# Recommender tower on one core: the loads and lookups of the opening reordered, one-hots of small-table lookups placed among the products

## The diff under test

The small tables come as one array of 128 rows (three of them zeros) in a single load, and the ids are broadcast to 128 partitions in place of 125. The first ids and the first part of W2 are issued ahead of the tables. VectorE makes the one-hots of tile 0 before it splits the tables, and those of tile 1 right after, into the `pairs[1]` buffer; TensorE looks both tiles up among the 26 sums, after sums 15 and 20 (before: tile 0 alone, after 16 and 18). ScalarE converts the ids of tile 0 before its first copy, and those of tile 1 before it copies sum 8 out of the ring (`IDS_FIRST` is 8; before, the ids of tile 0 were converted at 4). From tile 1 on, the 18 one-hot operations of a tile two ahead stand one by one between the products of a tile's second half, and the large product is in four pieces; before, the 18 operations of the next tile stood together ahead of the transpose.

```diff
@@ loads (SyncE's queue)
             sp.dma_start(vecs[:, :], vectors).then_inc(vecs_loaded, 16)
-            sp.dma_start(small_rows[:, 0:SMALL_BLOCKS8 * EMB].rearrange("p (f r) -> p f r", f=N8),
-                         rows8.rearrange("f (p a) k -> p f (a k)", a=PER8)).then_inc(small_rows_loaded, 16)
-            sp.dma_start(small_rows[:, SMALL_BLOCKS8 * EMB:SMALL_CHUNKS * EMB].rearrange("p (f r) -> p f r", f=N10),
-                         rows10.rearrange("f (p a) k -> p f (a k)", a=PER10)).then_inc(small_rows_loaded, 16)
+            load_ids(0)
             load_w2(0)
-            load_ids(0)
+            sp.dma_start(small_rows, rows_small).then_inc(small_rows_loaded, 16)
             for n in range(1, len(W2_PARTS) - 1):
                 load_w2(n)
...
             sp.dma_start(top2[:, :, :], w_top2.rearrange("(m p) n -> p m n", p=P)).then_inc(small_loaded, 16)
+            for k in (1, 2):
+
+                sp.wait_ge(ids_half_ready, k)
+                load_ids(k)
 
             sp.wait_ge(top_split, 2 * SPLITS - 1)
...
-            for k in (1, 2, 3):
-
-                sp.wait_ge(ids_half_ready, k)
-                load_ids(k)
+
+            sp.wait_ge(ids_half_ready, 3)
+            load_ids(3)
@@ VectorE, a tile
-            def product_tile(i, q, look=True):
-
-                if look:
-                    find_rows(i, q, 1, (q + 1) % 2)
+            def product_tile(i, q, look=True, find=True, late_look=False):
...
+                    if find and h == 1:
+                        await_ids(i, q, 2)
                     for d in range(NA):
...
+                        if find and h == 1:
+                            find_eight(i, q, 2, q % 2, d)
-                    nc.vector.tensor_tensor(
-                        dst[:, :, FIRST:FIRST + CROSS].rearrange("p t (a b) -> p t a b", b=NB_),
...
+                    for n in range(PIECES):
+                        at = slice(HALF // PIECES * n, HALF // PIECES * (n + 1))
+                        nc.vector.tensor_tensor(
+                            dst[:, at, FIRST:FIRST + CROSS].rearrange("p t (a b) -> p t a b", b=NB_),
...
+                        if find and h == 1:
+                            for a in range(PER10 * n // PIECES, PER10 * (n + 1) // PIECES):
+                                find_ten(i, q, 2, q % 2, a)
+                if look and late_look:
+                    add_parts(i, q, 1, (q + 1) % 2, 1)
@@ VectorE, the order of the opening
-            split_small()
             dve.wait_ge(row_of_ready, 1)
             find_rows(0, 0, 0, 0, first_onehots)
+            split_small()
+            find_rows(0, 1, 0, 1, second_onehots)
             split_dense()
+            split_top()
+            for k in range(2):
+                for group in range(2):
+                    add_parts(0, k, 0, k, group, (acc_first, acc_second)[group][k])
             set_ones(0)
-            split_top()
-            for group in range(2):
-                add_parts(0, 0, 0, 0, group, (acc_first, acc_second)[group][0])
             make_wide1((A0, B0))
...
-            product_tile(0, 0, look=False)
+            product_tile(0, 0, look=False, find=False)
             make_wide1((C0,))
             make_wide2()
 
             dve.wait_ge(wide_own, OWN_COPIES)
-            find_rows(0, 1, 0, 1)
-            for group in range(2):
-                add_parts(0, 1, 0, 1, group)
-            product_tile(0, 1, look=False)
             find_rows(0, 2, 0, 0)
-            for group in range(2):
-                add_parts(0, 2, 0, 0, group)
+            product_tile(0, 1, late_look=True)
@@ TensorE
-                if j in (LOOK_FIRST8, LOOK_FIRST10):
-                    look_up_first(int(j == LOOK_FIRST10))
+                if j in LOOK_EARLY:
+                    look_up_early(LOOK_EARLY.index(j), 0)
+                    look_up_early(LOOK_EARLY.index(j), 1)
...
-                look_up(0, 1, 0, 0)
+                look_up(0, 2, 0, 0)
                 sum_cross(0, 0)
-                look_up(0, 1, 0, 1)
                 sum_pairs(0, 0)
...
-                look_up(0, 2, 0, 0)
-                sum_triples(0, 1, 0, TRIPLES_FIRST)
-                look_up(0, 2, 0, 1)
-                sum_triples(0, 1, TRIPLES_FIRST, FIELDS)
-                look_up(0, 3, 0, 0)
+                    if n == LOOK8_AFTER:
+                        look_up(0, 2, 0, 1)
+                    if n == BANKS_PER_TILE - 2:
+                        look_up(0, 3, 0, 0)
+                sum_triples(0, 1, 0, FIELDS)
                 look_up(0, 3, 0, 1)
@@ ScalarE, the opening
+            convert_ids(0, 0, 0)
             for j in range(FIELDS):
                 if j == IDS_FIRST:
-                    convert_ids(0, 0, 0)
+                    convert_ids(0, 1, 0)
```

More of the change, by code:

```diff
@@ L47 @@
 A0, B0, C0 = 0, 8, 17
-assert NB_ == NC
+assert NB_ == NC and NA == 8
 OFF_BC = [2 * sum(NB_ - x for x in range(d)) for d in range(NB_)]
@@ L104, with build @@
 VECTORS = 2 + (TOP1 + 2 * TOP2) // P
-def build(nc, dense_ctx, ids, tables, w_top1, w_top2, w1, w2, vectors, ids_small, rows8, rows10, out):
+def build(nc, dense_ctx, ids, tables, w_top1, w_top2, w1, w2, vectors, ids_small, rows_small, out):
     ctx = ExitStack()
@@ L140, in build @@
         first_onehots = onehots_in(trip1[:, :, :].rearrange("p j n -> p (j n)"), 0)
+        second_onehots = onehots_in(pairs[1].rearrange("p t c -> p (t c)"), 0)
         later_onehots = onehots_in(sums_flat, 0)
         small_parts = sb("small_parts", [SMALL_PARTS, SMALL_CHUNKS, SPLITS, EMB], BF16)
-        ids_int = sb("ids_int", [SMALL_PARTS, NSMALL * P], mybir.dt.int32)
+        ids_int = sb("ids_int", [P, NSMALL * P], mybir.dt.int32)
         ids_half = [sb(f"ids_half{i}", [SMALL_PARTS, NSMALL * P], F16) for i in range(2)]
         early = pairs[0].rearrange("p t c -> p (t c)")
-        small_rows = early[0:SMALL_PARTS, 0:SMALL_CHUNKS * EMB]
+        small_rows = early[:, 0:SMALL_CHUNKS * EMB]
         dense_rows = early[:, SMALL_CHUNKS * EMB:SMALL_CHUNKS * EMB + TILES * DENSE].rearrange(
@@ L274, in build @@
         SMALL_LOADS = 3
-        LOOK_FIRST8, LOOK_FIRST10 = 16, 18
-        IDS_FIRST = 4
+        LOOK_EARLY = (15, 20)
+        IDS_FIRST = 8
         OWN_COPIES = 2 * (NA + NB_ + NC)
-        HALF_STEPS = G + 1 + NB_ + NA + 1
+        PIECES = 4
+        HALF_STEPS = G + 1 + NB_ + NA + PIECES
         def pair_column(l0, d):
@@ L315, in load_ids @@
             def load_ids(k):
-                sp.dma_start(ids_int[:, :], ids_small[k:k + 1, :].broadcast_to([SMALL_PARTS, NSMALL * P])
+                sp.dma_start(ids_int[:, :], ids_small[k:k + 1, :].broadcast_to([P, NSMALL * P])
                              ).then_inc(ids_int_loaded, 16)
@@ L522, in split_small @@
             def split_small():
-                dve.wait_ge(small_rows_loaded, 32)
-                left = small_rows.rearrange("p (x k) -> p x k", k=EMB)
+                dve.wait_ge(small_rows_loaded, 16)
+                left = small_rows[0:SMALL_PARTS].rearrange("p (x k) -> p x k", k=EMB)
                 for n in range(SPLITS):
@@ L559, in split_top, with await_ids, find_eight, find_ten @@
                         dve.wait_ge(top_split, 2 * b + 2)
+            def await_ids(i, q, more):
+                dve.wait_ge(ids_half_ready, through(i, q, 1, more + 1))
+            def find_eight(i, q, more, buf, a, onehots=later_onehots):
+                if a == 0:
+                    wait_for(dve, look_done, through(i, q, 2, 2 * more - 1))
+                nc.vector.tensor_scalar(
+                    onehots[0][:, a].rearrange("p f n -> p (f n)"), ids_half[buf][:, 0:N8 * P],
+                    row_of[0:SMALL_PARTS, a:a + 1], None, ALU.is_equal).then_inc(onehot_ready, 1)
+            def find_ten(i, q, more, buf, a, onehots=later_onehots):
+                if a == 0:
+                    wait_for(dve, look_done, through(i, q, 2, 2 * more))
+                nc.vector.tensor_scalar(
+                    onehots[1][:, a].rearrange("p f n -> p (f n)"), ids_half[buf][:, N8 * P:NSMALL * P],
+                    row_of[0:SMALL_PARTS, PER8 + a:PER8 + a + 1], None, ALU.is_equal).then_inc(onehot_ready, 1)
             def find_rows(i, q, more, buf, onehots=later_onehots):
-                dve.wait_ge(ids_half_ready, through(i, q, 1, more + 1))
+                await_ids(i, q, more)
                 for a in range(PER8):
[L566 to L571, removed]
-                for a in range(PER10):
[L573 to L578, removed]
+                    find_eight(i, q, more, buf, a, onehots)
+                for a in range(PER10):
+                    find_ten(i, q, more, buf, a, onehots)
             def add_parts(i, q, more, buf, group, acc=acc_look):
@@ L603, in product_tile @@
                 dve.sem_inc(rows_free, 1)
-                if look:
+                if look and not late_look:
                     add_parts(i, q, 1, (q + 1) % 2, 0)
@@ L607, in product_tile @@
                     if look and h == 1:
```

(52 more changed lines are left out.)

## The program it belongs to

```python
e  = stack([tbl_f[ids[:, f]] for f in range(26)], axis=1)      # 2048 x 26 x 32
x1 = einsum('bik,bjk,hij->bhk', e,  e, W1) + b1[None, :, None]  # 128 maps
x2 = einsum('bik,bjk,hij->bhk', x1, e, W2) + b2[None, :, None]  # 128 maps
z  = sum(concatenate([x1, x2], axis=1), axis=-1)                # 2048 x 256
h  = maximum(concatenate([z, dense_ctx], axis=1) @ W_top1 + b_top1, 0)
h  = maximum(h @ W_top2 + b_top2, 0)
y  = h @ W_top3
```

## Where the time went without the edit

| what | value |
|---|---|
| time, median of 3 runs | 517.38 us |
| the profiled execution: its time, its span | 516.62 us, 514.7 us |
| TensorE matmul busy | 471.6 us (92%) |
| TensorE weight load busy | 449.2 us (87%) |
| VectorE busy | 370.8 us (72%) |
| GpSimd busy | 349.6 us (68%) |
| ScalarE busy | 197.8 us (38%) |
| chain that ended last, TensorE's share | 83% |
| chain that ended last, VectorE's share | 12% |
| TensorE busy from 200 to 400 us | 200.00 us |
| TensorE busy from 0 to 35, 35 to 82, 82 to 117 us | 20.59, 35.79, 29.92 us |

### Its profile

One profiled execution on the slowest core, in us unless ns is written; L12 is line 12 of the kernel. 1 busy time (PEld: TensorE's weight loads), 2 busy tenths in 40 slices (PEclk: granted clock), 3 DMA queues, 4 the chain that ended last, 5 costly groups with the idle time before them and its releaser, 6 DMA issues.

```text
span 514.7 us, 12771 instructions
## 1 busy us (share of the span) xinstructions
PE 471.6 (92%) x4720; PEld 449.2 (87%) x4720; DVE 370.8 (72%) x1228; ACT 197.8 (38%) x520; POOL 349.6 (68%) x328
## 2 busy tenths in 40 slices
PE   0894987893899999999999999999999999999997
PEld 0452976893899999999999999999999999999995
DVE  1789986949986868778786969686868686848000
ACT  4459433310333424252525252424242433433432
POOL 6877887777777777877777778777877777700000
PEclk9997899896999999999999999999999999999999
DMA  7612020211012120202020211112121212100000
GB/s 187 187 29 74 12 56 14 43 27 43 15 22 49 21 50 17 49 14 55 12 50 19 38 31 28 40 24 44 22 46 22 48 21 48 20 10 10 8 7 0
DMA packets 24341, 19.47 MB, mean 38 GB/s; under 512 B 8935, under 2 KB 21277, under 8 KB 24314
## 3 DMA queue, kind: packets, MB, share of 16 engines
q1 hardware_dynamic: 14074, 13.87, 8.6%
q0 software_dynamic: 10240, 5.26, 8.2%
HBM read 16.05 MB, written 0.01 MB: 31 GB/s over the span
## 4 chain that ended last, share of the span: by engine, by line
PE 83%; DVE 12%; DMA 2%; ACT 1%; issue 1%; SPq 1%; DVEq 0%
PE acc_first L754 21%; PE acc_z L780 18%; PE acc_second L763 15%; PE acc_look L681 6%; PE acc_mlp L840 5%; PE acc_z L789 4%; PE acc_mlp L831 3%; DVE late L456 3%; PE acc_mlp L832 3%; DVE diag L617 2%; DVE pairs L620 2%; DMA weights<-in_L_rec_W 2%; PE acc_mlp L706 2%; PE acc_mlp L846 2%; DVE pairs L627 1%; DVE pairs L624 1%
## 5 line engine op out<-in xcount | busy, mean ns | idle before, releaser
L394 POOL DMA_INDIRECT rows<-in_tbl,ids_all x320 | 348.7, 1090 | 99.3 <-issue 96.9
L754 PE MATMUL acc_first<-diag,pairs 128*127 128x108 f32 x1024 | 142.4, 284 | 15.2 <-DVE pairs L627 15.2
L754 PEld LDWEIGHTS acc_first<-diag,pairs 128*127 128x127 f32 x1024 | 128.0, 197 | 19.3 <-issue 9.5
L617 DVE COPY diag<-raw 32x416 f32<-32x416 f32 x128 | 71.7, 560 | 45.6 <-PE acc_second L763 42.2
L763 PE MATMUL acc_second<-diag,pairs 128*89 128x92 f32 x1024 | 104.5, 246 | 0.0
L982 ACT COPY trip<-acc_first 127x432 f32<-127x432 f32 x128 | 66.4, 518 | 92.8 <-PE acc_first L754 89.6
L780 PE MATMUL acc_z<-trip,weights 127*128 127x128 f32 x832 | 98.2, 276 | 1.0 <-ACT weights L941 1.0
L780 PEld LDWEIGHTS acc_z<-trip,weights 127*128 127x128 f32 x832 | 95.4, 192 | 1.1 <-ACT weights L941 1.1
L763 PEld LDWEIGHTS acc_second<-diag,pairs 128*89 128x89 f32 x1024 | 95.7, 162 | 0.0
L620 DVE TENSOR_TENSOR pairs<-raw 128x288 f32<-128x288 f32 (+8 forms) x288 | 71.3, 320 | 0.0
L584 DVE TENSOR_REDUCE rows<-acc_look 128x160 f32<-128x480 f32 (+1 forms) x30 | 13.6, 453 | 43.3 <-PE acc_look L681 42.9
(11 more groups left out here) (95 smaller groups left out, 404.1 us busy)
## 6 DMA issues: line engine op xcount, KB each, us to landing
ids_int<-in_ids_small SPq DMA_DIRECT2D x17, 375.0 KB
rows<-in_tbl,ids_all POOLq DMA_INDIRECT x320
gram<-trip SPq DMA_DIRECT2D x112, 8.5 KB
trip<-trip SPq DMA_DIRECT2D x90, 18.0 KB
weights<-in_L_rec_W SPq DMA_DIRECT2D x2, 512.0 KB, 13.6
top<-in_W_top SPq DMA_DIRECT2D x2, 512.0 KB, 4.7
pairs<-in_rows SPq DMA_DIRECT2D x1, 625.0 KB
trip<-trip SPq DMA_DIRECT2D x32, 8.5 KB
```

The source lines that it names most:

```text
L394: nc.gpsimd.indirect_dma_start(out=rows[t % 2][:, EMB * f:EMB * (f + 1)], out_offset=None, in_=tables[f], in_offset=bass.IndirectOffsetOnA ...
L617: nc.vector.tensor_copy(diag[half % 2][lanes, :, 0:FIELDS, g], x[lanes]).then_inc(half_ready, 1)
L754: ins = nc.tensor.matmul(acc_first[n % 2][0:FIRST, FIELDS1 * G * x:FIELDS1 * G * (x + 1)], pairs[half % 2][:, t, 0:FIRST], diag[half % 2][ ...
```

## Measured

Change in run time: -1.8%.

The changed kernel takes 508.02 us (median of 4 runs, 507.24 to 509.49) against 517.31 us: a ratio of 0.9824, 95% interval 0.981 to 0.9838. It is 9.3 us faster. The profiled execution's span went from 514.7 to 505.3 us, 9.4 us.

The account below looks back on a forecast made before the run. TensorE was taken as full from about 150 us, so the gain lay in the first three tiles: 13 us up to tile 2 plus 4 within it, less 3 in the opening, net 14, giving 503 us (496.5 to 509.5, 8 in 10).

Parts of the forecast that it names:

- Tile 1's transpose: VectorE's transpose for tile 1, at 82.01 us before, was to come about 5 us earlier, its lookup now being done earlier.
- The woven one-hots: One-hots between the products lengthen the second half by 4.3 us; TensorE was to keep perhaps 1.5 us of this.
- Tile 2 was to start 13 us earlier: TensorE's start of tile 2, 125.00 us before, was to come at about 112 us: 13 us gained up to there.
- Within tile 2: From 124 to 151 us, waits lose 2.4 us and a clock of 0.89 about as much; 4 us were counted back.
- The opening: ScalarE waits at sum 8 for tile 1's ids, expected at about 25 us; weights start near 38 us: 3 us lost.
- W2's first part: In the first loads, W2's first part, landing after 9.68 us behind the tables before, was to land some 4 us earlier.
- The strongest way to a slower kernel: Tile 1's ids land 17 us or more later than thought, holding the ring; near 520 us. Any slowdown over 0.2%: 0.04.
- GpSimd's gathers: Gathers on GpSimd, taking nearly a tile's time each, could cap the gain near the end; no size given.

## Afterwards

### Why the prediction was right or wrong

The main cause. The changed kernel is 9.3 us faster because the one-hots and lookups of tile 1 and of the tiles behind it now run one tile further ahead, on loads that come early enough for it. The two belong together: the new loads alone, on the old schedule, took the time from 517.1 to 513.5 us, the new schedule on top of them gave some 5.5 us more, and the new schedule with the old loads took 521.7 us, more than the kernel before. In the kernel before, VectorE waited 4.65 and 2.74 us for tile 2's lookups, made the one-hots of tile 3, and only then transposed tile 2 (at 115.16 us, now at 102.37) and multiplied, and TensorE stood 2.42 and then 6.49 us until tile 2 began at 125.00 us. Now it begins at 116.44 us with no wait before it. Counted from VectorE's start on the weights (34.98 us before, 38.74 after), that is after 77.7 us in place of 90.0: 12.3 us gained. Of this 3.8 us were paid in the opening, and 0.9 us came on top within tile 2: 12.3 + 0.9 - 3.8 = 9.4 us, the difference of the spans. The earlier loads are what keeps the price of the opening that low: the new schedule with the old loads began the weights only at 51.56 us. With everything new but tile 1's own one-hots and lookup, which were put back behind the weights, the kernel took 512.4 us.

Step by step:

- The forecast was 503 us, between 496.5 and 509.5, with the gain in the first three tiles. The measured 508.0 us lies within it, near its upper end; the gain was put at 14 us and is 9.3.
- Tile 1's transpose was to come about 5 us earlier but for the opening. Counted from the start of the weights it came after 41.7 us in place of 47.0: 5.3 us. That step held. The woven one-hots were to cost TensorE some 1.5 us in the second half; it waited 1.38 us there.
- Tile 2 was to start 13 us earlier but for the opening. It was 12.3. That step held too, though TensorE itself, not VectorE, set the start of tile 1: it was still in tile 0's dense network until 93.40 us, 3.6 us after the first half's products were ready.
- Within tile 2, 4 us were to come back, from waits and from the clock. Measured: 30.89 us for tile 2 before, 30.03 after, so 0.9. This term is mis-sized and is the largest error, 3.1 of the 4.7 us that the gain fell short. The clock did come back (1.00 over the stretch, 0.89 before), but a wait of 2.88 us for one-hots took the place of one of 1.44 us. The forecast had no wait there. It arose because TensorE made tile 3's two lookups late in tile 1, one of them behind the 52 matmuls of the sums, and VectorE idled for the first (4.05 us) and began tile 2's second half, in which the one-hots are woven, only behind the second. With just these two lookups moved forward, the wait was gone and the kernel took 504.9 us.
- The opening was to lose 3 us, because tile 1's ids land near 25 us and the ring of PSUM banks stands still until then. It lost 3.8 us, but the account of it was wrong, and that the size came out near is luck. The ids were there at 20.49 us and TensorE stood only 1.13 us for the ring. VectorE stood 7.73 us, up to 26.95 us, in a wait for tile 0's lookup that the early one-hots inherit from the later ones and don't need, since they have a buffer of their own. The prediction didn't count this wait. With it taken out the kernel took 504.4 us, 3.6 us less.
- The loads: W2's first part was to land some 4 us earlier. It took 5.6 us in place of 9.7 and was issued 1.9 us sooner, so TensorE's first sum moved from 14.41 to 8.39 us, 6.0 us. The forecast named this, but not that without the new loads the schedule would have been a loss.
- The strongest way to a slower kernel was named as tile 1's ids landing 17 us or more later than the 25 us expected, holding the ring, with a time near 520 us. With the old loads they landed at 30.57 us, only 5.6 us later than that (10 us later than in the changed kernel), and the kernel took 521.7 us. So the danger was real and priced too low: the first sum was late as well (15.30 us), and VectorE idled 9.01 us behind the ring, in the wait that nothing needs.
- GpSimd's gathers were named as a cap near the end. No wait of that kind stands in the steady part after; they did hold tile 0's transpose, by 3.12 us, where the new loads alone were put on the old schedule.
- Weaving the one-hots between the products, which the forecast priced only as that longer second half, is worth about 2.5 us: in one block behind the products the wait in tile 2 was 4.59 us in place of 2.88, the clock fell after it (0.89 in place of 1.00 from 120 to 150 us), and the kernel took 510.5 us.

What stays open: how the gain of the loads divides between their order and the 128 partitions, which were never tried apart; what the one-hots two tiles ahead give from tile 2 on, since no kernel put them back by themselves, so that their part in the 12.3 us is read from the timelines; how much of the loss with the old loads would go if the needless wait went too; and how firm the 4.3 us are that the kernel lost with tile 1's lookup late again, since its runs spread from 508.2 to 514.0 us.

### What to carry to other kernels

Work moved into an opening is priced by what it then waits for, so follow it back to its first load: here, on late loads, the new schedule was 4 us slower than the kernel before, and on early ones 9 us faster. When a helper with counted waits is called in a new place, work out each wait's value for that call: one that nothing needed cost 3.6 us here. And where a consumer's inputs are made earlier, see what the producer itself now waits for; two lookups on the full engine, placed a few matmuls too late, gave back 3 us.

### What the runs showed of the hardware

- Partitions of a load: with tables and ids on 125 partitions, the first 21 us had troughs with a DMA share of 0.3 to 0.4 and some 110 to 145 GB/s; with 128 partitions and longer runs the share was 0.8 to 1.0 and the rate up to 426 GB/s. From 0 to 14 us the mean went from 196 to 264 GB/s. The order of the loads changed with it, and no run holds the one without the other.
- TensorE's clock after an idle stretch: with 4.59 us of waiting in tile 2 the next 40 lookup matmuls took 3.38 us and the clock of the stretch was 0.89; with 2.88 us in the same place they took 1.87 us and it was 1.00. The length of that wait doesn't tell it alone: with tile 1's lookup put back behind the weights, a wait of 3.00 us in that place was followed by 3.19 us for the same 40.
- An issue on SyncE's queue can stand long: the load behind the 128 KB of dense_ctx stood 12.54 us in the kernel before and 6.45 us after, and everything behind it on that queue stood with it, in the changed kernel the ids of tile 1 too. Why it stands is not shown.
